# One straight block over eight experts in place of a block per pair

**Profile.** The page is one execution under the profiler, slowest core; times in us unless marked ns, Lnnn a source line. Parts: engine busy times, 40 slices in busy tenths (PEclk is TensorE's granted clock), DMA queues, the critical chain, the costliest instruction groups (busy, mean ns, idle before and its releaser), DMA issues. The chain is left out here.

```text
span 4400.8 us, 88504 instructions
## 1 busy us (share of the span) xinstructions
PE 3967.8 (90%) x34732; PEld 3129.6 (71%) x34732; DVE 2651.1 (60%) x5038; ACT 2004.6 (46%) x3671; POOL 1853.7 (42%) x1616
## 2 busy tenths in 40 slices
PE   5885999759994499999999999999999999999996
PEld 2653444348883378878887888878888888888885
DVE  2546444354446676676667666677667666776663
ACT  1331233312222355555555555556555555655552
POOL 0000111100001466656665665666665666566561
PEclk9887677679995699999999999999999999999998
DMA  2000000000000210021002110021002100211001
GB/s 84 1 0 11 1 1 1 21 20 19 19 1 11 72 43 19 23 56 50 23 22 56 43 29 21 21 65 43 18 24 56 50 24 22 57 41 29 24 18 52
DMA packets 101725, 131.05 MB, mean 30 GB/s; under 512 B 28492, under 2 KB 73838, under 8 KB 100718
## 3 DMA queue, kind: packets, MB, share of 16 engines
q1 hardware_dynamic: 100830, 121.79, 10.0%
q10 hardware_dynamic: 528, 4.19, 0.2%
HBM read 63.76 MB, written 4.19 MB: 15 GB/s over the span
## 5 line engine op out<-in xcount | busy, mean ns | idle before, releaser
L1924 POOL TENSOR_TENSOR l_norm<-l_norm,l_minus_half 128x16 f32<-128x16 f32 x192 | 603.3, 3142 | 42.1 <-DVE l_norm L1973 31.0
L1704 PE MATMUL psum<-l_wq_hi,l_xT_hi 128*128 128x512 f32 x1152 | 506.2, 439 | 15.6 <-DVE l_xT_lo L1955 13.5
L1915 POOL TENSOR_TENSOR l_rot<-l_raw,l_turn 128x256 f32<-128x256 f32 x384 | 286.1, 745 | 549.9 <-ACT l_raw L1846 524.2
L1921 POOL TENSOR_TENSOR l_qr<-l_qr,l_rot 128x512 f32<-128x512 f32 x384 | 498.8, 1304 | 43.9 <-DVE l_qr L1964 23.1
L1706 PE MATMUL psum<-l_wq_hi,l_xT_lo 128*128 128x512 f32 x1152 | 457.7, 397 | 0.0
L1705 PE MATMUL psum<-l_wq_lo,l_xT_hi 128*128 128x512 f32 x1152 | 456.3, 396 | 0.0
L1869 ACT COPY l_probT<-psum 128x512 f32<-128x512 f32 x384 | 220.9, 589 | 437.8 <-PE psum L1747 437.6
L1845 ACT ACTIVATE l_sq<-psum 128x512 f32<-128x512 f32 x384 | 229.5, 598 | 318.6 <-PE psum L1706 305.3
L1777 PE MATMUL psum<-l_wo,l_oT 128*128 128x256 f32 x1536 | 347.2, 379 | 0.8 <-ACT l_oT L1874 0.8
L1796 PE MATMUL psum<-l_y_hi,l_w_hi 128*128 128x256 f32 x1056 | 316.8, 300 | 26.0 <-DVE l_h L2031 26.0
L1964 DVE TENSOR_TENSOR l_qr<-psum,l_turn 128x512 f32<-128x512 f32 x384 | 261.5, 682 | 114.8 <-ACT l_raw L1846 114.6
(11 more groups left out here) (287 smaller groups left out, 9304.7 us busy)
## 6 DMA issues: line engine op xcount, KB each, us to landing
l_v_even<-l_v_odd SPq DMA_DIRECT2D x168, 264.0 KB, 3.7
l_stage<-L_ffn_Wqkv SPq DMA_DIRECT2D x72, 256.0 KB, 3.2
ex_w<-L_ffn_w SPq DMA_DIRECT2D x16, 512.0 KB, 5.0
l_wo<-L_ffn_Wo SPq DMA_DIRECT2D x6, 1024.0 KB, 5.6
l_xs<-x_all SPq DMA_DIRECT2D x96, 64.0 KB
l_xs<-x_all SPq DMA_DIRECT2D x96, 63.5 KB
xa_wkv<-L_xattn_Wkv ACTq DMA_DIRECT2D x1, 4096.0 KB
l_stage<-L_ffn_W SPq DMA_DIRECT2D x12, 341.0 KB, 4.2
```

The source lines that it names most:

```text
L1704: nc.tensor.matmul(dst, xT_tile(xT_hi, d, t), wq_hi[:, d, cut], start=(d == 0), stop=False)
L1915: nc.gpsimd.tensor_tensor(r3[:, :, 0:HALF], q3[:, :, HALF:DH], sn[:, :, 0:HALF].to_broadcast([P, 8, HALF]), ALU.mult)
L1921: nc.gpsimd.tensor_tensor(qr[:, n % 4], qr[:, n % 4], rot[:, n % 2], ALU.add).then_inc(add_done, 1)
L1924: nc.gpsimd.tensor_tensor(norm[:, n % 4], norm[:, n % 4], minus_half[:], ALU.pow).then_inc(pow_done, 1)
```

**Timings so far.**

| what | value |
|---|---|
| median of 3 runs | 4405.45 us (4402.51 to 4410.64) |
| profiled execution | 4402.91 us, span 4400.8 us |
| busy: PE, PEld, DVE, ACT, POOL | 90%, 71%, 60%, 46%, 42% |
| first and last PE start of the experts' hidden products | 939.5 us, 1305.9 us |
| 1224.0 to 1320.0 us (last pair): PE busy, DVE busy, ACT busy | 91.59 us, 42.92 us, 22.81 us |
| granted clock there | 0.98 of full speed |
| ex_w loads: 16 of 512 KB, median from issue to landing | 5.0 us |

**Reference program.**

```python
E, TOP_K, FFN, D = 8, 2, 512, 256
probs = softmax(xf @ w_router)
g, eidx = top_k(probs, TOP_K)
masked = where(fe[None, :] == arange(E)[:, None], fg[None, :], -inf)
vals, idx = top_k(masked, CAP)            # CAP tokens for each expert
gates = where(isfinite(vals), vals, 0.0)
xe = xf[tok_of[idx]]
h = relu(einsum('ecd,edf->ecf', xe, w1))
ye = einsum('ecf,efd->ecd', h, w2) * gates[..., None]
y = zeros_like(xf).at[tok.reshape(-1)].add(ye.reshape(-1, d))
x = x + y
```

**Patch.** The four blocks become one, with 32 jobs written out. Expert e uses half e % 2 of the weight buffers. The splits of expert e + 1 stand after the hidden banks of the second job of expert e, and the fetch of expert e + 2 is released by the splits of expert e. The splits of expert 0 move into the block ahead of `gating`, where they wait for its weights to land. The copies of two columns of gates per pair go (the adds read `gates` itself), and so does a block that only waited for the weights. The matmuls, their shapes, their order within a job and the work of each step stay.

```diff
--- before.py
+++ after.py
@@ -1028,15 +1028,11 @@
 
 def experts(nc, mem, w):
 
-
-
-
-
     with ExitStack() as ctx:
         def sb(name, shape, dt=F32):
             return ctx.enter_context(nc.sbuf_tensor("ex_" + name, shape, dt))
 
-        x_all, bank, moe_inT = mem["x_all"], mem["bank"], mem["moe_inT"]
+        x_all, bank, moe_inT, gates = mem["x_all"], mem["bank"], mem["moe_inT"], mem["gates"]
         NF = FF // P
         w1 = sb("w1", [P, 2, DC, FF])
         w2 = sb("w2", [P, 2, NF, D])
@@ -1045,133 +1041,138 @@
         w2_parts = sb("w2_parts", [P, 2, 2, NF, D], F32R)
         in_parts = sb("in_parts", [P, 2, B, DC, S], F32R)
         h_parts = sb("h_parts", [P, 2, 2, NF, S], F32R)
-        gate = sb("gate", [P, 2, NT])
-        sems = Semaphores(nc, ctx, "ex", "wload gate_in split_high split_low h_full high_done y_full y_read")
-        wload, gate_in, split_high, split_low, h_full, high_done, y_full, y_read = sems.all
+        sems = Semaphores(nc, ctx, "ex", "load_even load_odd in_high in_low split_high split_low h_full high_done low_done y_full y_added")
+        load_even, load_odd, in_high, in_low, split_high, split_low, h_full, high_done, low_done, y_full, y_added = sems.all
+        arrived = (load_even, load_odd)
         products = ((0, 0), (0, 1), (1, 0))
-        jobs = [(k, b) for k in range(2) for b in range(B)]
-
-        def load(sp, pair):
-            for k in range(2):
-                sp.dma_start(w1[:, k], w["w1"][2 * pair + k].rearrange("(c p) n -> p c n", p=P)).then_inc(wload, 16)
-                sp.dma_start(w2[:, k], w["w2"][2 * pair + k].rearrange("(c p) n -> p c n", p=P)).then_inc(wload, 16)
-
+        jobs = [(e, b) for e in range(E) for b in range(B)]
+
+        def load(sp, e):
+            sp.dma_start(w1[:, e % 2], w["w1"][e].rearrange("(c p) n -> p c n", p=P)).then_inc(arrived[e % 2], 16)
+            sp.dma_start(w2[:, e % 2], w["w2"][e].rearrange("(c p) n -> p c n", p=P)).then_inc(arrived[e % 2], 16)
+
+        def split_of(n):
+
+            e = n // 2
+            src, dst = ((w1, w1_parts), (w2, w2_parts))[n % 2]
+            return src[:, e % 2], dst[:, e % 2, 0], dst[:, e % 2, 1]
+
+        def high(act, n):
+            e = n // 2
+            act.wait_ge(arrived[e % 2], 32 * (e // 2 + 1))
+            if e >= 2:
+                act.wait_ge(y_full, T * B * (e - 1))
+            src, high_to, _ = split_of(n)
+            nc.scalar.copy(high_to, src).then_inc(split_high, 1)
+
+        def low(dve, n):
+            src, high_from, low_to = split_of(n)
+            dve.wait_ge(split_high, n + 1)
+            nc.vector.tensor_tensor(low_to, src, high_from, ALU.subtract).then_inc(split_low, 1)
 
         with nc.Block() as block:
             @block.sync
             def _(sp):
                 load(sp, 0)
+                load(sp, 1)
 
             @block.scalar
             def _(act):
                 for b in range(B):
-                    nc.scalar.copy(in_parts[:, 0, b], moe_inT[:, b]).then_inc(split_high, 1)
+                    nc.scalar.copy(in_parts[:, 0, b], moe_inT[:, b]).then_inc(in_high, 1)
+                high(act, 0)
+                high(act, 1)
 
             @block.vector
             def _(dve):
                 for b in range(B):
-                    dve.wait_ge(split_high, b + 1)
-                    nc.vector.tensor_tensor(in_parts[:, 1, b], moe_inT[:, b], in_parts[:, 0, b], ALU.subtract).then_inc(split_low, 1)
-                dve.wait_ge(split_low, B)
+                    dve.wait_ge(in_high, b + 1)
+                    nc.vector.tensor_tensor(in_parts[:, 1, b], moe_inT[:, b], in_parts[:, 0, b], ALU.subtract).then_inc(in_low, 1)
+                low(dve, 0)
+                low(dve, 1)
+                dve.wait_ge(in_low, B)
+                dve.wait_ge(split_low, 2)
         gating(nc, mem, w)
+
+        order = []
+        for m in range(len(jobs) + 1):
+            if m < len(jobs):
+                order += [("part", NF * m + f) for f in range(NF)]
+                if m % B == 1 and m // B < E - 1:
+                    order += [("split", 2 * (m // B + 1)), ("split", 2 * (m // B + 1) + 1)]
+            if m >= 1:
+                order += [("add", T * (m - 1) + t) for t in range(T)]
+
         with nc.Block() as block:
             @block.sync
             def _(sp):
-                sp.wait_ge(wload, 16 * 4)
+                for e in range(2, E):
+                    sp.wait_ge(split_low, 2 * (e - 2) + 2)
+                    load(sp, e)
+
+            @block.tensor
+            def _(pe):
+                def second(m):
+                    e, b = jobs[m]
+                    pe.wait_ge(split_low, 2 * e + 2)
+                    pe.wait_ge(low_done, NF * m + NF)
+                    for t in range(T):
+                        n = T * m + t
+                        if n >= 4:
+                            pe.wait_ge(y_added, n - 3)
+                        for f in range(NF):
+                            for i, j in products:
+                                mm = nc.tensor.matmul(bank[4 + n % 4][:, 0:D], h_parts[:, m % 2, i, f, t * P:(t + 1) * P], w2_parts[:, e % 2, j, f, :],
+                                                      start=(f == 0 and i + j == 0), stop=(f == NF - 1 and i == 1))
+                        mm.then_inc(y_full, 1)
+
+                for m, (e, b) in enumerate(jobs):
+                    pe.wait_ge(split_low, 2 * e + 1)
+                    for f in range(NF):
+                        n = NF * m + f
+                        if n >= 4:
+                            pe.wait_ge(low_done, n - 3)
+                        for d in range(DC):
+                            for i, j in products:
+                                mm = nc.tensor.matmul(bank[n % 4][:], w1_parts[:, e % 2, i, d, f * P:(f + 1) * P], in_parts[:, j, b, d, :],
+                                                      start=(d == 0 and i + j == 0), stop=(d == DC - 1 and i == 1))
+                        mm.then_inc(h_full, 1)
+                    if m >= 1:
+                        second(m - 1)
+                second(len(jobs) - 1)
+
+            @block.scalar
+            def _(act):
+                for kind, n in order:
+                    if kind == "split":
+                        high(act, n)
+                    elif kind == "part":
+                        m = n // NF
+                        act.wait_ge(h_full, n + 1)
+                        if m >= 2:
+                            act.wait_ge(y_full, T * (m - 1))
+                        nc.scalar.activation(h_parts[:, m % 2, 0, n % NF], bank[n % 4][:], ACT.Relu).then_inc(high_done, 1)
+
+            @block.vector
+            def _(dve):
+                for kind, n in order:
+                    if kind == "split":
+                        low(dve, n)
+                    elif kind == "part":
+                        m = n // NF
+                        dve.wait_ge(high_done, n + 1)
+                        nc.vector.scalar_tensor_tensor(h_parts[:, m % 2, 1, n % NF], bank[n % 4][:], 0.0, h_parts[:, m % 2, 0, n % NF],
+                                                       ALU.max, ALU.subtract).then_inc(low_done, 1)
+                    else:
+                        (e, b), t = jobs[n // T], n % T
+                        dve.wait_ge(y_full, n + 1)
+                        if n >= B * T:
+                            dve.wait_ge(y_added, n - B * T + 1)
+                        xs = x_all[:, b, t * D:(t + 1) * D]
+                        nc.vector.scalar_tensor_tensor(xs, bank[4 + n % 4][:, 0:D], gates[:, b * T + t, e:e + 1], xs,
+                                                       ALU.mult, ALU.add).then_inc(y_added, 1)
+                dve.wait_ge(y_added, T * len(jobs))
         clear(nc, sems.all)
-
-
-
-        order = [("split", 0), ("split", 1)]
-        for m in range(len(jobs) + 1):
-            if m < len(jobs):
-                order += [("part", NF * m + f) for f in range(NF)]
-            if m == 0:
-                order += [("split", 2), ("split", 3)]
-            if m >= 1:
-                order += [("add", T * (m - 1) + t) for t in range(T)]
-        reads = {step: i + 1 for i, step in enumerate([step for step in order if step[0] != "split"])}
-
-        def body(pair, last):
-            with nc.Block() as block:
-                @block.sync
-                def _(sp):
-                    if not last:
-                        sp.wait_ge(split_low, 4)
-                        load(sp, pair + 1)
-                        sp.wait_ge(wload, 16 * 4)
-
-                @block.tensor
-                def _(pe):
-                    def second(m):
...
-                    for k in range(2):
-                        nc.vector.tensor_copy(gate[:, k, :, None], mem["gates"][:, :, bass.ds(2 * pair + k, 1)]).then_inc(gate_in, 1)
-                    dve.wait_ge(gate_in, 2)
...
-            clear(nc, sems.all)
-        with nc.Fori(0, E // 2 - 1) as pair:
-            body(pair, False)
```

(1 more changed line is left out.)

**Outcome.** The kernel needs nearly the same time, 0.34% less.

The kernel after takes 4390.19 us in the median (4384.04 to 4397.2, 8 runs), against 4403.98 us before (4396.34 to 4411.69, 8 runs): a ratio of 0.9966, 95% interval 0.9952 to 0.9979, so 9 to 21 us less.

What follows compares the result with a forecast made beforehand. The prediction took TensorE to be the bound inside a pair of experts. Three boundaries of 5.75 us save 17.3 us, with moved splits, loads and start at zero: 4405.5 - 17.3 = 4388.2 us, range 4381 to 4394 us.

Steps and rivals of the forecast that it cites:

- Three boundaries of 5.75 us each, all on the path, 17.3 us: Between pairs of experts: each pair's end costs 5.75 us; removing three saves 17.3 us, all on the path.
- A slow restart and a pipeline that fills again: Behind each pair's end: TensorE restarting slowly and its pipeline refilling, about 1.65 us of the 5.75 us.
- Barrier and split as the two parts of the pause: At each pair's end: TensorE stands still 4.10 us through the barrier, the cast and VectorE's subtraction of the first weights.
- Splits in mid-expert off the path: Inside an expert: 1.99 us of casts fit ScalarE's 6.54 us gap; 2.36 us of subtractions delay only the adds.
- the way to the other side: Mid-expert: all seven splits hold TensorE for 1.99 + 2.36 us, 30.4 us in all, giving 4418.6 us; thought unlikely.
- Loads, fetched a whole expert ahead, never waited for: In the expert stage: weight fetches run a whole expert ahead, so no load is waited for.
- The start cancels, give or take 1.5 us: Around gating: expert 0's split (2.4 us) and a boundary (under 1 us) go; the earlier block grows 2.36 us plus up to 1.

**Why the prediction was right.**

The main cause: between two pairs of experts the kernel before stopped TensorE for 3.9 to 4.1 us, long enough here for its granted clock to fall to 0.50 of full speed, and that cost another 1.7 us. Three such boundaries went, and nothing took their place; the expert stage fell from 379.93 to 362.39 us, and the kernel from 4403.98 to 4390.19 us.

- **Three boundaries of 5.75 us each, all on the path, 17.3 us.** The step held. The stage gave back 17.54 us. Of it 4.13 + 4.10 + 3.94 = 12.2 us is TensorE's idle time, and 1.70 + 1.65 + 1.68 = 5.0 us clock time lost behind it. With a barrier and a serial split for every expert, seven boundaries, the stage took 406.04 us and the kernel was 0.7% slower than before: the cost is one per boundary and shows in the measured time.
- **"A slow restart and a pipeline that fills again", 1.65 us.** The size was right and the reason half named. It is the clock: 0.50 for the first 3 us behind the pause, 1.2 GHz of 2.4, and 1.00 from the fifth. No other price of refilling of more than some 0.1 to 0.2 us per boundary is left over. The Trainium skill, page "TensorE: Matmul & The Clock Gate", section "Part 1: The HAM clock gate (the "warmup" mystery)", says in other words that the half clock is the resting state and that activity lifts it; the traces agree, with 0.50 within the first two microseconds behind every pause of 3.7 to 4.1 us between experts and 1.00 while TensorE worked on.
- **Barrier and split as the two parts of the pause.** The sum took the boundary as one price, which was safe because the change removes it whole. Taken apart it doesn't add up from its halves. With the barriers kept and the splits made ahead, the pauses were 1.54 to 1.78 us and the stage was 5.5 us longer than after; with no barriers and the split left at the switch, they were 1.71 us and the stage was 5.8 us longer. Together that is 11.3 us of 17.5. The rest, 6.2 us, exists only where both stand in one row. 5.0 us of it is clock time: neither short pause moved the granted clock from 1.00, and the long one did. The other 1.2 us was not taken apart; two things bear on it, one each way: the first cast, some 1 us per boundary, runs under the second product where there is no barrier, and the wait for the last add, some 0.5 us, is in both short pauses and only once in the long one. Either half of the change alone brought some 12 us of the 17.5 (12.0 and 11.7 us, read in the stage).
- **Splits in mid-expert off the path.** Held: the splits of the next expert's weights, moved into the middle of an expert, cost TensorE nothing. ScalarE's casts took 1.9 us of a 6.54 us gap, three of four adds were late, and the hidden banks of the next job came 11.22 us after the last, as everywhere. The 30 us that the prediction named as the way to the other side, seven splits that each hold TensorE, did not come: from 952 to 1300 us TensorE has no idle time.
- **Loads, fetched a whole expert ahead, never waited for.** Held inside the stage, where no cast waited for weights. Ahead of gating the casts did wait 1.79 us for expert 0's weights.
- **The start cancels, give or take 1.5 us.** Held as a sum, +0.23 us. Its two terms: the block ahead of gating grew by 3.48 us where 2.36 to 3.36 was expected, and that is a slip of 0.1 us in its upper end. The load landed when the input splits ended, as expected (876.90 and 876.93 us); behind it came one cast of 1.04 us, put at up to 1 us, and the subtractions of 2.36 us. The stretch from there to the first expert matmul shrank by 3.25 us.
- **The device loop**, which the prediction left out of its sum, was rightly left out: written out as blocks with nothing else changed, the kernel measured a ratio of 1.0 (0.9987 to 1.0012) and the stage 379.29 us, 0.6 us less.
- **The whole time.** 4388.2 us was forecast, 4390.19 us measured. That the two are only 2 us apart is in part luck. The forecast starts from 4405.5 us, the median of 3 runs, where 8 runs gave 4403.98 us, and takes off 17.3 us, where the medians differ by 13.8 us; the two differences, 1.5 and 3.5 us, work against each other. The touched stretches of the traces differ by 17.3 us, and both 13.8 and 17.3 us lie inside the interval of 9 to 21 us. Stages that no variant touches moved by themselves by more than 3.5 us: the part ahead of the experts took 861 or 872 us, with a granted clock of 0.79 or 0.71 from 400 to 500 us. Why it takes one value or the other was not tried.

**What to carry to other kernels.**

Price a barrier between tiles by what stands in one row with it. Where TensorE is the bound, add up its whole pause (the drain, the barrier, the first serial steps behind it), and then read the granted clock of the first microseconds behind the pause: here boundaries with pauses of 1.5 to 1.8 us cost 1.8 to 1.9 us each, and those with pauses of some 4 us cost 5.8 us. If a barrier can't go, moving the serial preparation in front of it may bring most of the gain (here 12.0 of 17.5 us). And where a change is worth less than the spread of the whole kernel, cut the trace by marks that both kernels have and compare the stretch.

**What the runs showed of the hardware that was not expected.**

- The price of a pause was not proportional to it. Six pauses of 1.54 to 1.78 us left the granted clock at 1.00. All 13 pauses of 3.7 to 4.1 us between experts (in the kernel before, its loop written out, and the block per expert) cost 1.65 to 2.54 us of clock time on top.
- The clock fell sometimes only after work had begun again: with the loop written out it was 0.67, 0.75 and 0.84 in the first microsecond behind the three pauses and 0.50 in the second; at the first boundary of the kernel with a block for every expert it was 1.00 and then 0.50. So the loss isn't seen if only the first microsecond is read. That first boundary:

```profile
990.16:991.16 1.00, 1.00 (x4) 0.86 (x5) 1.00 (x1) 0.00 (x0) 0.00 (x0) 1.00 0.00 0
991.16:992.16 1.00, 1.00 (x4) 0.74 (x3) 0.08 (x1) 0.00 (x0) 0.00 (x0) 0.50 0.00 0
```

- In the block per expert the loss was 1.7 us at the first boundary and 2.5 us at the six others, at the same work. The pause was 3.71 us at the first and 3.76 to 3.79 us at the others; but the loop written out lost only 1.7 us behind pauses of 3.79 us, so the length of the pause doesn't explain it. What does was not tried.
- An all-engine barrier with a clearing of a semaphore, with nothing serial behind it, held TensorE for 1.5 to 1.8 us, some 0.5 us of them the wait for VectorE's last add.
